# A graph layer whose relu stays in its PSUM bank, and VectorE adds the old nodes from there

## The chip, the cores and the metric

One core of a Trainium2 chip. The metric is the device time of one execution in microseconds (us), the median of three runs. TensorE multiplies, VectorE and ScalarE work element by element, GpSimd issues the gathers, SyncE the plain transfers.

## The reference

Input: 50,000 nodes of 128 features and 50,000 edges, sorted by destination. First an attention layer over the edges and two layer norms, then three message layers, then a residual and a layer norm:

```python
for l in range(3):
    m = relu(concatenate([x[dst], x[src]], axis=-1) @ psi_w[l] + psi_b[l])
    agg = segment_sum(m, dst, num_segments=n) * inv_deg
    x = relu(concatenate([x, agg], axis=-1) @ phi_w[l] + phi_b[l]) + x
return x @ dp_w + dp_b
```

All of it is float32.

## The kernel before

The program has a stage that lays out the edges and makes a table, a stage for the attention layer, and one stage for each of the three message layers (layers 0, 1 and 2 here). Only the last three are touched.

A message layer goes through the nodes in 118 batches of 424. Features lie on the partitions, nodes along the row. For a batch i:

- SyncE loads the old node values `xt_b` (128x424, one of 6 buffers) and a row of slot numbers `dl_b`.
- GpSimd issues four indirect DMAs of 128 rows each into `rows_b` (one of 6 buffers, line 1383). They fetch the source rows of the batch's edges from a table in DRAM. The indices stand in `idx_b`, which VectorE copies six batches ahead (line 1401). Each group of four waits for its indices and for the buffer.
- TensorE multiplies the node windows by psi_dst (line 1478, 4 products); VectorE adds the bias and writes `z_b` (1588); TensorE spreads them to the edge slots with a one-hot matrix `to_slot` (line 1486, made by VectorE in line 1391); VectorE adds the gathered rows, `pre_b` (1605); ScalarE takes the relu, `m_b` (1551); TensorE sums the messages into the nodes with `to_node` (line 1494, made by VectorE in 1599); ScalarE copies the sums to `agg_b` (1543).
- Then the update. TensorE writes `phi_x` and `phi_agg` products into PSUM bank 1 (lines 1501 and 1502). ScalarE adds the bias, takes the relu and writes `relu_b`, a single SBUF tile (1547). VectorE adds `relu_b` and `xt_b` into `xnew_b` (1619). In layers 0 and 1 TensorE multiplies `xnew_b` by the next layer's psi_src (1513) and ScalarE copies the result to `yrow_b`, which goes to DRAM as the next gather table; `xnew_b` itself is also written to DRAM. In layer 2 TensorE multiplies by dp (1510), VectorE adds the residual (`fsum`, 1583), TensorE transposes (1522), and the layer norm follows: `bn_stats` (1593), `bn_aggr` into `fmv` (1612), ScalarE's logarithm and exponential `flog` and `frstd` (1560, 1562), `fshift` on VectorE (1577), and the scaled rows (1537).

Every engine runs the same loop over batches, with the steps of a batch shifted against each other: in iteration i TensorE does step 1478 of batch i, 1486 of i-1, 1494 of i-2, 1501 and 1502 of i-3, 1510 or 1513 of i-4. The order inside an iteration is the order of the program text; an engine goes on only when its semaphores are reached. Six iterations make a turn of the hardware loop. The queues are in order on every engine.

VectorE's order in an iteration of layers 0 and 1 is `to_slot`, `z_b`, `to_node` (4 instructions), `pre_b`, `idx_b`, `xnew_b`. In layer 2 it is `fshift`, `fsum`, `to_slot`, `z_b`, `bn_stats` (4), `to_node` (4), `pre_b`, `idx_b`, `bn_aggr` (4), `xnew_b`. ScalarE's order in layers 0 and 1 is `agg_b`, `relu_b`, `m_b`, `yrow_b`; in layer 2 it is the scaled rows (4), `agg_b`, `relu_b`, `m_b`, `flog`, `frstd`.

Two waits guard the update's buffers. ScalarE's relu waits until VectorE has added the batch before (`g_xnew`), since `relu_b` is single. TensorE's product into bank 1 waits until the relu of the batch before has read the bank (`g_relu`).

Of the kernel before, what the change touches and what calls it, by code (L numbers as in the profile page):

```python
# [25 lines left out]
ALU = mybir.AluOpType  # L26
ACT = mybir.ActivationFunctionType
# [4 lines left out]
D = 128  # L32
# [4 lines left out]
BN = 424  # L37
# [8 lines left out]
UNROLL = 6  # L46
# [75 lines left out]
def wait(eng, sem, value):  # L122

    if not isinstance(value, int) or value > 0:
        eng.wait_ge(sem, value)


def gnn_kernel(nc, xT, x, dst_heads, dst_raw, edge_cuts, src_flat, dst_pad, w_src, w_dst, attn, w_out, b_out, gamma, beta, norm_cols,
               psi_dst, psi_src, psi_b, phi_x, phi_agg, phi_b, dp_w, dp_b, out):
    ctx = ExitStack()  # L130
    with ctx:
        scope = [ctx]

        def sb(name, shape, dt=FP32):
            return scope[-1].enter_context(nc.sbuf_tensor(name, shape, dt))
# [40 lines left out]
        phi_b_col = sb("phi_b_col", [D, LAYERS])  # L176
# [1235 lines left out]
        pre_b = sb("pre_b", [SLOTS, 2, K * D])  # L1412
        m_b = sb("m_b", [SLOTS, 2, K * D])
        agg_b = sb("agg_b", [D, 2, BN])
        relu_b = sb("relu_b", [D, BN])
        xnew_b = sb("xnew_b", [D, UNROLL, BN])
        yrow_b = sb("yrow_b", [CP, UNROLL, CT, D])
        x1_b = sb("x1_b", [D, 3, BN])
# [49 lines left out]
        def layer_tensor(pe, l):  # L1468
            base, ins, turns = l * BATCHES, uses(UNROLL, l), uses(UNROLL, l)
            last_layer = l == LAYERS - 1  # L1470

            def body(i):
                j, k, q, y = i.back(1), i.back(2), i.back(3), i.back(4)
                if i.live():
                    pe.wait_ge(x_in[i.slot(UNROLL)], (i.use(UNROLL, 1) + ins[i.slot(UNROLL)]) * 16)
                    wait(pe, g_zev, i.n(base))
                    for b in range(K):
                        last = nc.tensor.matmul(wide[0][:, b * D:(b + 1) * D], xt_b[:, i.slot(UNROLL), FROM[b]:FROM[b] + WIN],  # L1478
                                                psi_dst_s[:, l, :], start=True, stop=True)
                    last.then_inc(g_z, 1)  # L1480
                if j.live():
                    pe.wait_ge(g_zev, j.n(base + 1))
                    pe.wait_ge(g_slot1h, j.n(base + 1))
                    wait(pe, g_pre, j.n(base))
                    for b in range(K):
                        last = nc.tensor.matmul(wide[1][:, b * D:(b + 1) * D], to_slot[:, j.slot(2), b * SLOTS:(b + 1) * SLOTS],  # L1486
                                                z_b[:, j.slot(2), b * D:(b + 1) * D], start=True, stop=True)
                    last.then_inc(g_u, 1)
                if k.live():
                    pe.wait_ge(g_m, k.n(base + 1))  # L1490
                    pe.wait_ge(g_node1h, k.n(base + 1))
                    wait(pe, g_aggev, k.n(base))
                    for b in range(K):
                        last = nc.tensor.matmul(bank[0][:, FROM[b]:FROM[b] + WIN], m_b[:, k.slot(2), b * D:(b + 1) * D],  # L1494
                                                to_node[:, k.slot(2), b, :], start=b == 0, stop=b == K - 1,
                                                skip_group_check=True)
                    last.then_inc(g_agg, 1)
                if q.live():
                    pe.wait_ge(g_aggev, q.n(base + 1))
                    wait(pe, g_relu, q.n(base))  # L1500
                    nc.tensor.matmul(bank[1][:, 0:BN], phi_x_s[:, l, :], xt_b[:, q.slot(UNROLL), :], start=True, stop=False)  # L1501
                    nc.tensor.matmul(bank[1][:, 0:BN], phi_agg_s[:, l, :], agg_b[:, q.slot(2), :], start=False, stop=True).then_inc(g_q, 1)  # L1502
                if y.live():

                    pe.wait_ge(g_xnew, y.n(base + 1))
                    if last_layer:
                        wait(pe, f_sum, y.n(-1))
                    wait(pe, g_yev, y.n(base - 1) if not last_layer else base)
                if y.live() and last_layer:
                    nc.tensor.matmul(bank[2 + y.slot(2)][:, 0:BN], dp_s[:], xnew_b[:, y.slot(UNROLL), :], start=True, stop=True).then_inc(g_y, 1)  # L1510
                elif y.live():
                    for c in range(CT):
                        last = nc.tensor.matmul(bank[2 + y.slot(2)][0:CP, c * D:(c + 1) * D], xnew_b[:, y.slot(UNROLL), c * CP:(c + 1) * CP],  # L1513
                                                psi_src_s[:, l + 1, :], start=True, stop=True)
                    last.then_inc(g_y, 1)
                t = i.back(5)
                if last_layer and t.live():

                    pe.wait_ge(f_sum, t.n(1))
                    wait(pe, g_yev, t.n(base - 1) if not t.fixed or t.n() >= 2 else base)  # L1520
                    for c in range(CT):
                        last = nc.tensor.transpose(bank[6 + t.slot(2)][0:CP, c * D:(c + 1) * D], fsum[:, t.slot(2), c * CP:(c + 1) * CP], ident[:])
                    last.then_inc(f_rows, 1)
            walk(pe, body, BATCHES, 5 if last_layer else 4)

        def layer_scalar(act, l):
            base, ins, turns = l * BATCHES, uses(UNROLL, l), uses(UNROLL, l)
            last_layer = l == LAYERS - 1

            def body(i):  # L1530
                j, k, q, y = i.back(1), i.back(2), i.back(3), i.back(4)
                f, g = i.back(6), i.back(7)
                if last_layer and g.live():
                    act.wait_ge(f_sh, g.n(1))
                    wait(act, g_yo[g.slot(UNROLL)], (g.use(UNROLL) + turns[g.slot(UNROLL)]) * 16 * len(PARTS))
                    for c in range(CT):
                        last = nc.scalar.activation(yrow_b[:, g.slot(UNROLL), c, :], bank[6 + g.slot(2)][0:CP, c * D:(c + 1) * D], ACT.Identity,  # L1537
                                                    bias=fshift[:, g.slot(2), c:c + 1], scale=frstd[:, g.slot(2), c:c + 1])
                    last.then_inc(g_yev, 1)
                if k.live():  # L1540
                    act.wait_ge(g_agg, k.n(base + 1))
                    wait(act, g_q, k.n(base - 1))
                    nc.scalar.copy(agg_b[:, k.slot(2), :], bank[0][:, 0:BN]).then_inc(g_aggev, 1)  # L1543
                if q.live():
                    act.wait_ge(g_q, q.n(base + 1))
                    wait(act, g_xnew, q.n(base))
                    nc.scalar.activation(relu_b[:], bank[1][:, 0:BN], ACT.Relu, bias=phi_b_col[:, l:l + 1]).then_inc(g_relu, 1)  # L1547
                if j.live():
                    act.wait_ge(g_pre, j.n(base + 1))
                    wait(act, g_agg, j.n(base - 1))  # L1550
                    nc.scalar.activation(m_b[:, j.slot(2), :], pre_b[:, j.slot(2), :], ACT.Relu).then_inc(g_m, 1)  # L1551
                if y.live() and not last_layer:
                    act.wait_ge(g_y, y.n(base + 1))
                    wait(act, g_yo[y.slot(UNROLL)], (y.use(UNROLL) + turns[y.slot(UNROLL)]) * 16 * len(PARTS))
                    nc.scalar.copy(yrow_b[:, y.slot(UNROLL), :, :].rearrange("p c d -> p (c d)"), bank[2 + y.slot(2)][0:CP, :]).then_inc(g_yev, 1)
                if last_layer and f.live():

                    act.wait_ge(f_mv, f.n(1))
                    wait(act, f_rstd, f.n())
                    nc.scalar.activation(flog[:].unsqueeze(2), fmv[:, f.slot(2), :, 1:2], ACT.Ln, bias=eps_col[0:CP, 0:1]).then_inc(f_log, 1)  # L1560
                    act.wait_ge(f_log, f.n(1))
                    nc.scalar.activation(frstd[:, f.slot(2), :], flog[:], ACT.Exp, scale=-0.5).then_inc(f_rstd, 1)
            walk(act, body, BATCHES, 7 if last_layer else 4)

        def layer_vector(dve, l):
            base, ins, turns = l * BATCHES, uses(UNROLL, l), uses(UNROLL, l)
            last_layer = l == LAYERS - 1
            v = nc.vector
            first_indices(g_idx)

            def body(i):
# [42 lines left out]
                if q.live():  # L1614
                    dve.wait_ge(g_relu, q.n(base + 1))
                    if not last_layer:
                        wait(dve, cols_out[q.slot(UNROLL)], (q.use(UNROLL) + ins[q.slot(UNROLL)]) * 16)
                    wait(dve, g_y, q.n(base + 1 - UNROLL) if not q.fixed or q.n() >= UNROLL else base)
                    v.tensor_tensor(xnew_b[:, q.slot(UNROLL), :], relu_b[:], xt_b[:, q.slot(UNROLL), :], ALU.add).then_inc(g_xnew, 1)  # L1619
            walk(dve, body, BATCHES, 7 if last_layer else 3, reach=UNROLL - 1, short=1)  # L1620

        with nc.Block() as block:
# [134 lines left out]
```

## Time and profile before

| | us |
|---|---|
| median of three runs | 3026.9 |
| lowest and highest | 3024.21, 3031.26 |
| the profiled execution, own time | 3025.45 |
| its span | 3023.6 |
| layer 0, from 1128 to 1742 | 614 |
| layer 1, from 1742 to 2360 | 618 |
| layer 2, from 2360 to the end | 663.6 |

The mean granted TensorE clock is 0.982 of full speed. Times in rows are counted from the span's start. The busy share of an engine is an average; a stage is read by the wait that ends last in it. A matmul's end in the profile is modelled, so the distance between the starts of two groups tells more than a group's length.

### The profile page before, as it was taken

What the parts mean: (1) busy time and instruction counts of PE and PEld (TensorE: products, weight loads), DVE (VectorE), ACT (ScalarE), POOL (GpSimd) and SP (SyncE); (2) the same over time, 40 slices, a digit from 0 to 9 for tenths busy, and PEclk for the clock granted to TensorE, in tenths of its full rate; (3) what the DMA queues carried; (4) which work ended last, traced back from release to release, by engine and by line L of the source; (5) the groups of instructions that cost most, each with busy time, mean ns of one, the idle gap of its engine ahead of it and who ended that gap; (6) DMA issues with size and microseconds to landing.
All of it is one profiled execution on the core that took longest, in us unless ns stands there. A gap on an engine that the chain in (4) does not pass through costs nothing.

```text
span 3023.6 us, 70042 instructions
## 1 busy us (share of the span) xinstructions
PE 2847.1 (94%) x18353; PEld 2300.6 (76%) x18353; DVE 2224.7 (74%) x5843; ACT 1720.1 (57%) x3463; POOL 1884.4 (62%) x1901
## 2 busy tenths in 40 slices
PE   5859999999999979999999989999999899999998
PEld 5656777777777748888888878888888677777776
DVE  5238878888888846766666656666666699999998
ACT  2437877878788753444444434444444366666666
POOL 1057645555555107777777667777777677777774
PEclk9979999999999999999999999999999999999999
DMA  8975655555555327878888778878788678877876
GB/s 261 374 232 156 177 157 162 166 161 165 162 162 168 108 75 228 236 230 227 232 230 229 207 211 232 230 228 230 229 228 228 184 219 218 218 218 218 218 217 166
DMA packets 552629, 619.56 MB, mean 205 GB/s; under 512 B 70803, under 2 KB 445129, under 8 KB 552371
## 3 DMA queue, kind: packets, MB, share of 16 engines
q1 hardware_dynamic: 438808, 467.67, 51.7%
q0 software_dynamic: 61936, 124.72, 17.0%
q10 hardware_dynamic: 51744, 25.70, 2.9%
q8 instruction: 40, 0.66, 0.1%
q14 instruction: 101, 0.82, 0.1%
HBM read 411.58 MB, written 206.21 MB: 204 GB/s over the span
## 4 chain that ended last, share of the span: by engine, by line
PE 37%; POOL 34%; issue 16%; DMA 6%; ACT 4%; DVE 1%; POOLq 1%; SPq 1%; ACTq 0%; DVEq 0%
POOL rows_b L1383 33%; DMA hs_table<-hs_out 4%; PE bank L984 3%; PE bank L1003 3%; PE bank L995 3%; PE bank L1486 3%; PE bank L1009 3%; PE bank L1013 3%; PE bank L989 3%; PE bank L985 3%; PE bank L1494 3%; PE bank L1478 2%; PE bank L1501 2%; PE bank L1502 2%; PE bank L1510 2%
## 5 line engine op out<-in xcount | busy, mean ns | idle before, releaser
L1383 POOL DMA_INDIRECT rows_b<-y_table,idx_b x1416 | 1405.2, 992 | 593.4 <-issue 404.5
L966 POOL DMA_INDIRECT frows_b<-hs_table,fidx_b x472 | 469.7, 995 | 473.9 <-DVE fpre_b L1161 228.7
L1605 DVE TENSOR_TENSOR pre_b<-bank,rows_b 128x512 f32<-128x512 f32 x354 | 244.1, 690 | 291.8 <-issue 184.1
L1478 PE MATMUL bank<-psi_dst_s,xt_b 128*128 128x128 f32 x2832 | 381.8, 279 | 30.3 <-DMA xt_b<-xT 16.2
L1486 PE MATMUL bank<-z_b,to_slot 128*128 128x128 f32 x2832 | 388.8, 281 | 21.9 <-DVE pre_b L1605 20.2
L1543 ACT COPY agg_b<-bank 128x424 f32<-128x424 f32 x354 | 182.4, 515 | 393.8 <-PE bank L1494 391.6
L1599 DVE TENSOR_SCALAR to_node<-iota_row,dloc_c,invdeg_c 128x128 f32<-128x128 f32 x1416 | 397.3, 361 | 0.0
L1551 ACT ACTIVATE m_b<-pre_b 128x512 f32<-128x512 f32 x354 | 222.2, 628 | 272.9 <-DVE pre_b L1605 271.5
L1494 PE MATMUL bank<-to_node,m_b 128*128 128x128 f32 x2832 | 374.4, 275 | 2.1 <-ACT m_b L1551 2.1
L1478 PEld LDWEIGHTS bank<-psi_dst_s,xt_b 128*128 128x128 f32 x2832 | 351.1, 195 | 33.0 <-issue 27.5
L1486 PEld LDWEIGHTS bank<-z_b,to_slot 128*128 128x128 f32 x2832 | 346.8, 193 | 35.9 <-issue 23.3
L1547 ACT ACTIVATE relu_b<-bank,phi_b_col 128x424 f32<-128x424 f32 x354 | 217.1, 613 | 257.2 <-PE bank L1502 257.1
L1494 PEld LDWEIGHTS bank<-to_node,m_b 128*128 128x128 f32 x2832 | 344.7, 192 | 2.8 <-ACT m_b L1551 2.8
L1501 PE MATMUL bank<-xt_b,phi_x_s 128*128 128x424 f32 x708 | 310.7, 521 | 0.0
L1502 PE MATMUL bank<-agg_b,phi_agg_s 128*128 128x424 f32 x708 | 309.7, 519 | 0.0
L1513 PEld LDWEIGHTS bank<-psi_src_s,xnew_b 128*106 128x106 f32 x1888 | 235.6, 172 | 83.1 <-issue 81.8
L1619 DVE TENSOR_TENSOR xnew_b<-relu_b,xt_b 128x424 f32<-128x424 f32 x354 | 209.2, 591 | 108.2 <-ACT relu_b L1547 88.8
L1588 DVE TENSOR_TENSOR z_b<-bank,psi_b_bc 128x512 f32<-128x512 f32 x354 | 242.2, 684 | 7.1 <-PE bank L1478 2.6
L1513 PE MATMUL bank<-psi_src_s,xnew_b 128*106 128x128 f32 x1888 | 244.9, 273 | 0.9 <-DVE xnew_b L1619 0.9
L1502 PEld LDWEIGHTS bank<-agg_b,phi_agg_s 128*128 128x128 f32 x708 | 134.5, 190 | 117.3 <-issue 117.3
L1537 ACT ACTIVATE yrow_b<-bank,fshift,frstd 106x128 f32<-106x128 f32 x472 | 177.3, 456 | 32.0 <-DVE fshift L1577 32.0
L1391 DVE TENSOR_SCALAR to_slot<-dl_b,iota_col 128x512 f32<-128x512 f32 x354 | 178.5, 504 | 21.8 <-DMA dl_b<-dloc_d 21.5
(157 smaller groups left out, 4647.1 us busy)
## 6 DMA issues: line engine op xcount, KB each, us to landing
dl_b<-dloc_d SPq DMA_DIRECT2D x354, 256.0 KB
xt_b<-xT SPq DMA_DIRECT2D x354, 212.0 KB
xT<-xnew_b SPq DMA_DIRECT2D x236, 212.0 KB
y_table<-yrow_b SPq DMA_DIRECT2D x236, 192.0 KB
fdl_b<-dloc_d SPq DMA_DIRECT2D x118, 256.0 KB
xt_in<-in_xT SPq DMA_DIRECT2D x98, 256.0 KB, 4.8
hs_table<-hs_out ACTq DMA_DIRECT2D x98, 256.0 KB, 6.8
fx_b<-in_xT SPq DMA_DIRECT2D x118, 212.0 KB, 3.1
```

What stands on the lines that cost most here:

```text
L966: nc.gpsimd.indirect_dma_start(frows_b[:, i.slot(AHEAD), k, :], None, hs_table, bass.IndirectOffsetOnAxis(ap=fidx_b[:, i.slot(AHEAD), k:k ...
L1383: nc.gpsimd.indirect_dma_start(rows_b[:, i.slot(UNROLL), k, :], None, table, bass.IndirectOffsetOnAxis(ap=idx_b[:, i.slot(UNROLL), k:k + 1 ...
L1478: last = nc.tensor.matmul(wide[0][:, b * D:(b + 1) * D], xt_b[:, i.slot(UNROLL), FROM[b]:FROM[b] + WIN], psi_dst_s[:, l, :], start=True, s ...
L1486: last = nc.tensor.matmul(wide[1][:, b * D:(b + 1) * D], to_slot[:, j.slot(2), b * SLOTS:(b + 1) * SLOTS], z_b[:, j.slot(2), b * D:(b + 1) ...
L1494: last = nc.tensor.matmul(bank[0][:, FROM[b]:FROM[b] + WIN], m_b[:, k.slot(2), b * D:(b + 1) * D], to_node[:, k.slot(2), b, :], start=b == ...
L1501: nc.tensor.matmul(bank[1][:, 0:BN], phi_x_s[:, l, :], xt_b[:, q.slot(UNROLL), :], start=True, stop=False)
L1502: nc.tensor.matmul(bank[1][:, 0:BN], phi_agg_s[:, l, :], agg_b[:, q.slot(2), :], start=False, stop=True).then_inc(g_q, 1)
L1513: last = nc.tensor.matmul(bank[2 + y.slot(2)][0:CP, c * D:(c + 1) * D], xnew_b[:, y.slot(UNROLL), c * CP:(c + 1) * CP], psi_src_s[:, l + 1 ...
L1551: nc.scalar.activation(m_b[:, j.slot(2), :], pre_b[:, j.slot(2), :], ACT.Relu).then_inc(g_m, 1)
L1588: v.tensor_tensor(z_b[:, i.slot(2), :].rearrange("p (k d) -> p k d", k=K), wide[0][:, 0:BS].rearrange("p (k d) -> p k d", k=K), psi_b_bc[: ...
L1599: last = v.tensor_scalar(to_node[:, j.slot(2), b, :], iota_row[:], dloc_c[:, bass.ds(j.n(0, K) + b, 1)], invdeg_c[:, bass.ds(j.n(0, K) + b ...
L1605: v.tensor_tensor(pre_b[:, j.slot(2), :], wide[1][:, 0:K * D], rows_b[:, j.slot(UNROLL), :, :].rearrange("p k d -> p (k d)"), ALU.add).the ...
```

## The change

`relu_b` is gone. ScalarE's relu reads bank 1 and writes its result back to the same place in bank 1. VectorE's add takes that as its first operand, so one of its operands now lies in PSUM and one in SBUF. ScalarE's relu no longer waits for VectorE; TensorE's next product into bank 1 now waits for VectorE's add of the batch before (`g_xnew`) and not for the relu (`g_relu`).

```diff
-        relu_b = sb("relu_b", [D, BN])
...
                 if q.live():
                     pe.wait_ge(g_aggev, q.n(base + 1))
-                    wait(pe, g_relu, q.n(base))
+                    wait(pe, g_xnew, q.n(base))
...
                 if q.live():
                     act.wait_ge(g_q, q.n(base + 1))
-                    wait(act, g_xnew, q.n(base))
-                    nc.scalar.activation(relu_b[:], bank[1][:, 0:BN], ACT.Relu, bias=phi_b_col[:, l:l + 1]).then_inc(g_relu, 1)
+                    nc.scalar.activation(bank[1][:, 0:BN], bank[1][:, 0:BN], ACT.Relu, bias=phi_b_col[:, l:l + 1]).then_inc(g_relu, 1)
...
-                    v.tensor_tensor(xnew_b[:, q.slot(UNROLL), :], relu_b[:], xt_b[:, q.slot(UNROLL), :], ALU.add).then_inc(g_xnew, 1)
+                    v.tensor_tensor(xnew_b[:, q.slot(UNROLL), :], bank[1][:, 0:BN], xt_b[:, q.slot(UNROLL), :], ALU.add).then_inc(g_xnew, 1)
```

## Rows read from the trace of the kernel before

**Rows 1.** The windows view: each engine's busy time in the three layers.

```profile
1128.00:1742.00 614.00, 595.99 (x4248) 511.64 (x4248) 404.55 (x1057) 256.60 (x472) 456.56 (x472) 0.99 0.79 226
1742.00:2360.00 618.00, 597.64 (x4248) 512.82 (x4248) 405.54 (x1057) 257.10 (x472) 458.81 (x472) 0.99 0.78 225
2360.00:3023.60 663.60, 640.63 (x4012) 507.23 (x4012) 600.66 (x2237) 418.56 (x1062) 489.79 (x472) 0.98 0.77 210
```

**Rows 2.** The chain of work, 1800 to 2300 us (layer 1), by line.

```profile
by line: POOL rows_b L1383 73.4%; issue 24.8%; POOLq L125 0.5%; POOLq L1380 0.5%; POOLq L115 0.4%; POOLq L210 0.3%
```

**Rows 3.** The gathers of that window: duration in ns, least, median, most.

```profile
L1383 POOL DMA_INDIRECT rows_b<-y_table,idx_b x391: 940/944/1373, 1799.7 to 2299.1; - x196
```

**Rows 4.** Timeline in layer 0: start, us, engine, operation, idle before it.

```profile
1258.54 1.06 PE L1478 MATMUL bank<-psi_dst_s,xt_b 128*128 128x128 f32 x8
1258.60 0.60 DVE L1619 TENSOR_TENSOR xnew_b<-relu_b,xt_b 128x424 f32<-128x424 f32 x1 [1.46 <-ACT relu_b L1547]
1258.66 1.37 POOL L1383 DMA_INDIRECT rows_b<-y_table,idx_b  x1 [0.30 <-issue]
...
1261.22 0.88 PE L1501 MATMUL bank<-xt_b,phi_x_s 128*128 128x424 f32 x2
...
1263.52 0.72 PE L1478 MATMUL bank<-psi_dst_s,xt_b 128*128 128x128 f32 x5
```

**Rows 5.** Timeline in layer 1: the same two instructions, the last such pair of that layer.

```profile
2286.07 0.59 DVE L1619 TENSOR_TENSOR xnew_b<-relu_b,xt_b 128x424 f32<-128x424 f32 x1
...
2286.27 1.21 POOL L1383 DMA_INDIRECT rows_b<-y_table,idx_b  x1 [0.30 <-issue]
```

**Rows 6.** Timeline in layer 0: a gather that starts under `to_slot`.

```profile
1289.00 0.48 DVE L1391 TENSOR_SCALAR to_slot<-dl_b,iota_col 128x512 f32<-128x512 f32 x1
1289.12 1.17 POOL L1383 DMA_INDIRECT rows_b<-y_table,idx_b  x1 [0.30 <-issue]
```

**Rows 7.** The chain of work, 2420 to 2950 us (layer 2), by line.

```profile
by line: PE bank L1486 16.0%; PE bank L1494 13.8%; PE bank L1478 13.7%; PE bank L1501 11.0%; PE bank L1502 11.0%; PE bank L1510 11.0%; POOL rows_b L1383 10.0%; PE bank L1522 6.7%; issue 4.2%; DMA rows_b<-y_table,idx_b 0.8%; DVE pre_b L1605 
```

**Rows 8.** Waits, 2420 to 2950 us: us in total, times, longest.

```profile
DVE fshift L1577 <- ACT frstd L1562: 27.5, 98, 0.3
...
DVE pre_b L1605 <- DMA rows_b<-y_table,idx_b: 0.2, 1, 0.2
```

**Rows 9.** Timeline in layer 2: one iteration on VectorE and what lies beside it.

```profile
2694.42 0.68 DVE L1605 TENSOR_TENSOR pre_b<-bank,rows_b 128x512 f32<-128x512 f32 x1
...
2695.38 0.56 DVE L1619 TENSOR_TENSOR xnew_b<-relu_b,xt_b 128x424 f32<-128x424 f32 x1
2695.44 1.32 POOL L1383 DMA_INDIRECT rows_b<-y_table,idx_b  x1 [0.30 <-DVE idx_b L1401]
...
2696.22 0.16 DVE L1577 SCALAR_TENSOR_TENSOR fshift<-fmv,frstd 106x4 f32<-106x4 f32 x1 [0.28 <-ACT frstd L1562]
...
2696.99 0.53 DVE L1391 TENSOR_SCALAR to_slot<-dl_b,iota_col 128x512 f32<-128x512 f32 x1
2697.06 0.94 POOL L1383 DMA_INDIRECT rows_b<-y_table,idx_b  x1 [0.30 <-issue]
2697.11 0.88 PE L1501 MATMUL bank<-xt_b,phi_x_s 128*128 128x424 f32 x2
```

**Rows 10.** Costliest groups: busy us, mean ns, idle before and what ended it.

```profile
L1605 DVE TENSOR_TENSOR pre_b<-bank,rows_b 128x512 f32<-128x512 f32 x354 | 244.1, 690 | 291.8 <-issue 184.1
...
L1547 ACT ACTIVATE relu_b<-bank,phi_b_col 128x424 f32<-128x424 f32 x354 | 217.1, 613 | 257.2 <-PE bank L1502 257.1
...
L1619 DVE TENSOR_TENSOR xnew_b<-relu_b,xt_b 128x424 f32<-128x424 f32 x354 | 209.2, 591 | 108.2 <-ACT relu_b L1547 88.8
```

**Rows 11.** The same grouping with shapes apart: a sum of two SBUF tiles.

```profile
L1109 DVE TENSOR_TENSOR fmsg_b<-frows_b,alpha 128x512 f32<-128x512 f32 x118 | 80.9, 686 | 8.4 <-issue 8.4
```

**Rows 12.** Timeline in layer 1: a `to_slot` that starts late under a gather.

```profile
2055.34 0.94 POOL L1383 DMA_INDIRECT rows_b<-y_table,idx_b  x1 [0.30 <-issue]
...
2055.89 0.64 DVE L1391 TENSOR_SCALAR to_slot<-dl_b,iota_col 128x512 f32<-128x512 f32 x1
```

## Prediction, made before the changed kernel ran

> **What bounds the kernel now.** I read the windows of the three message layers first, since the change touches nothing else: TensorE is busy for 596 to 641 us of each, and GpSimd for 457, 459 and 490 [rows 1]. That does not say who leads, because the 0.30 us between two gathers are not counted as busy. The chain of work does: in the middle of layer 1 it runs through GpSimd's gathers and the gaps between them alone, 73.4% and 24.8% [rows 2]. The gathers follow each other without any other wait, and so their own length sets these layers. In layer 0 they take 456.56 us, and with 472 gaps of 0.30 us 598 of the layer's 614. An undisturbed gather takes 0.94 us (least 940 ns, median 944), yet the longest takes 1373 ns [rows 3]. At 0.943 us each, 472 gathers would take 445.1 us; so layers 0 and 1 hold 11.5 and 13.7 us of lengthened gathers.
>
> TensorE comes close behind. It repeats its work every 4.98 us when nothing stops it (1258.54 to 1263.52) [rows 4], which is 588 us for 118 batches. GpSimd without any lengthened gather would need 472 x 1.243 = 587 us. So a shorter gather pays in layers 0 and 1, but not below TensorE's 588 us, and against GpSimd's present 598 and 600 that leaves 10 to 12 us a layer.
>
> Layer 2 is another case. Its chain is given to TensorE [rows 7], with 10% on gathers, but VectorE and ScalarE are what closes the circle: VectorE does not wait for gathered rows (0.2 us in all), and in all 98 batches of the window it waits 0.28 us for ScalarE's `frstd` after `xnew_b` [rows 8, 9]. The path is `pre_b`, `m_b`, `flog`, `frstd`, `fshift`, `fsum`, `to_slot`, `z_b`, `bn_stats`, `to_node`, `pre_b`. `xnew_b` lies beside it with that 0.28 us to spare.
>
> **What lengthens a gather.** In layer 0 `xnew_b` starts at 1258.60 and ends at 1259.20. A gather that starts at 1258.66 takes 1.37 us, 0.43 more than undisturbed [rows 4]. In layer 1 `xnew_b` runs from 2286.07 to 2286.66; the gather at 2286.27 takes 1.21 us, 0.27 more [rows 5]. In both the extra is what `xnew_b` still had to run, less about 0.11 us. Going through the timelines of both layers I count 46 gathers that start under `xnew_b` and are lengthened (the two shown are the first and the last): 19 in layer 0 by 5.1 us in sum, and 27 in layer 1 by 6.9 us. Gathers that start under `pre_b` or `z_b`, which take one operand from PSUM, are not lengthened by them. The rest of the excess stands beside `to_slot` (0.48 us, a gather starting under it at 1289.12 takes 1.17) [rows 6] and `to_node`. So I read it as VectorE holding something that a gather needs at its start, when both of VectorE's tile operands lie in SBUF, or in the one-operand forms `to_slot` and `to_node`. The new `xnew_b` has one operand in PSUM, as `pre_b` has.
>
> **The change part by part.**
> 1. VectorE's add, PSUM and SBUF in place of SBUF twice. No row has the 128x424 add with a PSUM operand; the nearest pair is 128x512: 690 ns with PSUM [rows 10] against 686 ns for two SBUF tiles [rows 11]. I take the difference, +4 ns on today's 591 [rows 10]. Below stands 690 x 424/512 = 571 ns (20 less), above the wide one's own 690 (99 more). Any of these hides: in layers 0 and 1 VectorE is busy for 405 of 614 us [rows 1], in layer 2 the 0.28 us cover it [rows 9]. Without cover the 4 ns would cost 354 x 0.004 = 1.4 us, the 99 ns 35 us. The Trainium skill speaks against the change here: its page VectorE: DVE Perf Modes, in the section on the TRN2 errata, gives a PSUM source 120 cycles of fixed cost and an SBUF source 58, at 0.96 GHz 65 ns more. By it the sum would be 0.065 x 118 = 7.7 us more of VectorE's time in layer 2, hidden in the same way. The trace's pair of rows has 4 ns and disagrees with it.
> 2. ScalarE's relu, written to PSUM. The trace has no ScalarE write to PSUM. From below: 0 more than 613 ns [rows 10], and no reason excludes a gain. From above: reading and writing one bank could take turns and double the relu, 0.61 us more. Even that is covered in layers 0 and 1: `xnew_b` would end at 1259.81, and its user on TensorE, the next product into bank 1, starts at 1261.22; `m_b`, which ScalarE does behind the relu, would be done by about 1258.60 + 0.61 + 0.7 = 1259.9, and line 1494 comes two groups behind 1258.54, at 1260.3 (three groups take 2.68 us, 0.89 each) [rows 4]. In layer 2 `xnew_b` has no idle time before it at all in the waits, so its relu is done early. Gain and loss both end as slack; I take 0.
> 3. The waits. Relu no longer waits for the add before; it had been waiting for TensorE's product throughout (257.1 of 257.2 us) [rows 10], so nothing is won. TensorE's product into bank 1 now waits for the add. It comes 1261.22 - 1259.20 = 2.0 us after the add's end in layer 0 [rows 4] and 2697.11 - 2695.94 = 1.17 us after it in layer 2 [rows 9]. Queued behind it are lines 1502 and 1510 or 1513 and then the next batch. When rows come late, `pre_b` is late and the add with it, but TensorE must then wait for `pre_b` (line 1486) and `m_b` (1494) first and has two groups of 0.89 us to do before it reaches 1501, while the add ends some 0.8 us after `pre_b`. Cost 0; the bound above is 118 x 3 waits of a few tens of ns, some 5 us, if that cover were gone.
> 4. The gathers. The 12.0 us of layers 0 and 1 go. They do not go whole: a gather that is no longer held starts the next one at another place, and some of those will fall under `to_slot` or `to_node`. These two account for the remaining 6.4 us in layer 0 and 6.8 in layer 1; a quarter more is 3 us. So 9 us. Bounds: nothing (all given back, or TensorE takes over) and 14 us (the clashes with `to_slot` thin out too).
> 5. Layer 2. GpSimd's gathers there hold 490 - 445 = 44.7 us of excess [rows 1], most of it under `xnew_b` (the gather at 2695.44 takes 1.32) [rows 9]. VectorE does not wait for them, so their shortening is not worth anything by itself. But it shifts the next gather from 2697.06 to 2696.68, ahead of `to_slot` at 2696.99. Today that `to_slot` starts just ahead of the gather and takes 0.53 us in place of 0.48 [rows 9]; this occurs in about half of the batches. 59 x 0.05 = 3 us, of which I take 2. Bounds 0 and 4.
>
> Sum: 9 + 2 = 11 us from the profiled execution's 3025.5 gives 3014.5. That execution lies 1.4 us under the median of the runs, so on the median 3016.
>
> **The rivals.**
> A. The gathers do not get shorter, or their gain is taken by something else. For it: TensorE is only 10 us behind, and gathered rows arrive unevenly, so TensorE has stalls that it can't make up in 0 to 0.1 us a batch. Against: in both layers it still keeps up with GpSimd. Time 3024 to 3030, no change. A rule would lead here too: that an add of two tiles keeps off GpSimd's issuing of DMAs altogether. The 46 gathers speak against it. The Trainium skill, SBUF: State Buffer, section Who interferes with whom, infers that such an add takes only the shared read side while making descriptors needs the write side; the same section says that two SBUF inputs contend with a GpSimd instruction that reads SBUF, and an indirect gather reads its indices there. By the first the time would be 3027, by the second my forecast; the trace sides with the second.
> B. Slower: in layer 2 the gathers come to lie so that `to_slot` starts about 0.55 us after a gather's start. Such a `to_slot` takes 0.64 us against 0.48 [rows 12], and it is on the path of layer 2. In all batches this costs 118 x 0.16 = 19 us; against 9 us won in layers 0 and 1 it gives 3036. It decides from 57 batches on (9 / 0.16). Against it: the group's first gather waits for `idx_b` and starts at 2695.44, the second would start at 2696.68, and `to_slot` at 2696.99 comes 0.31 us behind it [rows 9].
> C. A larger gain: the gathers settle into places without clashes, 11.5 + 13.7 us less and 4 in layer 2, bounded by TensorE to some 20 us: 3007.
>
> **How the numbers follow.** Forecast 0.52, A 0.27, B 0.11, C 0.10. The forecast's own range is 3010 to 3021, A's 3021 to 3030. The range 3008 to 3029 leaves out most of B and part of C, and so holds 8 in 10. Within 0.2% (6 us, about what a measurement of this kernel can tell from no change) is 3021 to 3033. Faster: C and the forecast, less a small part of it that falls short: 0.60. Within: A and that part: 0.29. Slower: 0.11.
>
> **What would show it.** Layers 0 and 1 shorter by 3 to 7 us each, GpSimd busy for some 452 us in each; no gather lengthened that starts under `xnew_b`; `xnew_b` at 595 to 600 ns; relu near 613 ns; no wait of line 1501 for `xnew_b`. Layer 2: gathers some 460 us busy, group starts that wait for `idx_b`, `to_slot` at 0.48 throughout, the layer 0 to 4 us shorter. Wrong if `to_slot` in layer 2 shows 0.6, if line 1486 waits for `pre_b` more often, or if the gathers stay at 457 us.

## The result and the profile after

| | before | after |
|---|---|---|
| median of seven runs, us | 3024.26 | 3013.70 |
| lowest and highest | 3019.94, 3031.26 | 3009.77, 3019.81 |
| ratio, 95% interval | | 0.9965, 0.9954 to 0.9976 |
| the profiled execution, own time and span | 3025.45, 3023.6 | 3019.81, 3017.9 |

The change makes the kernel 10.6 us faster, 0.35%. A ratio, here and below, need not be the quotient of the two medians. The two profiled executions lie only 5.6 us apart, the one of after being the slowest of its seven, so the stages are compared one by one. Each layer is taken from its first gather to the first gather of the next:

| | before | after | difference |
|---|---|---|---|
| ahead of layer 0 (same code) | 1129.4 | 1132.4 | +2.9 |
| layer 0 | 616.0 | 611.9 | -4.1 |
| layer 1 | 618.2 | 613.6 | -4.6 |
| layer 2 | 659.9 | 660.0 | +0.1 |

The part ahead of layer 0 is not touched by the change; over twelve profiles of kernels with this same part it lies between 1124.9 and 1132.4 us. So 8.7 us are won in layers 0 and 1, and nothing in layer 2.

The windows view after, with the columns of [rows 1]; GpSimd's busy time is the last one with a count:

```profile
1132.00:1744.00 612.00, 594.90 (x4248) 511.99 (x4248) 407.52 (x1057) 253.32 (x472) 451.67 (x472) 0.99 0.78 227
1744.00:2358.00 614.00, 596.04 (x4248) 512.38 (x4248) 405.79 (x1057) 255.17 (x472) 453.11 (x473) 0.99 0.79 226
2358.00:3017.90 659.90, 639.77 (x4012) 505.72 (x4012) 601.71 (x2236) 416.67 (x1062) 457.45 (x472) 0.99 0.77 211
```

GpSimd is busy for 4.9 and 5.7 us less in layers 0 and 1, and for 32 us less in layer 2. In the first two this moves the end of the layer by nearly as much. In layer 2 it moves nothing: the waits of that layer, 2420 to 2950 us, hold no row of an engine that waits for a gather.

The chain of layer 1, in the middle of the layer, still lies wholly with the gathers and their gaps, as in [rows 2]:

```profile
by line: POOL rows_b L1383 73.1%; issue 25.2%; POOLq L125 0.5%; POOLq L1380 0.5%; POOLq L115 0.4%; POOLq L210 0.3%
```

The costliest groups, as in [rows 10], now read:

```profile
L1383 POOL DMA_INDIRECT rows_b<-y_table,idx_b x1416 | 1362.2, 962 | 608.2 <-issue 416.0
...
L1545 ACT ACTIVATE bank<-bank,phi_b_col 128x424 f32<-128x424 f32 x354 | 208.2, 588 | 260.2 <-PE bank L1501 260.1
...
L1617 DVE TENSOR_TENSOR xnew_b<-bank,xt_b 128x424 f32<-128x424 f32 x354 | 207.7, 587 | 139.0 <-ACT bank L1545 137.2
```

The add takes 587 ns against 591, the relu that writes PSUM 588 ns against 613 for the one that wrote SBUF. Neither is what the time came from, as the experiments show.

The timeline of layer 0 has the same meeting as [rows 4], `xnew_b` starting just ahead of a gather:

```profile
1322.27 0.60 DVE L1617 TENSOR_TENSOR xnew_b<-bank,xt_b 128x424 f32<-128x424 f32 x1 [1.49 <-ACT bank L1545]
1322.30 0.94 POOL L1383 DMA_INDIRECT rows_b<-y_table,idx_b  x1 [0.30 <-issue]
```

Before, a gather that started 0.06 us behind `xnew_b` took 1.37 us; this one starts 0.03 us behind it and takes 0.94. Not all such gathers stay clean. Ten microseconds later the same pair is followed by `to_slot`:

```profile
1332.23 0.60 DVE L1617 TENSOR_TENSOR xnew_b<-bank,xt_b 128x424 f32<-128x424 f32 x1 [1.44 <-ACT bank L1545]
1332.30 1.05 POOL L1383 DMA_INDIRECT rows_b<-y_table,idx_b  x1 [0.30 <-issue]
...
1332.75 0.48 DVE L1391 TENSOR_SCALAR to_slot<-dl_b,iota_col 128x512 f32<-128x512 f32 x1
```

The extra 0.11 us here belongs to `to_slot`, which starts 0.45 us into the gather. That is read from the pattern here; experiment 7 shows it. The gathers of layers 0 and 1 together, least, median and most in ns (most before: 1373, as in [rows 3]):

```profile
L1383 POOL DMA_INDIRECT rows_b<-y_table,idx_b x944: 941/947/1197, 1132.4 to 2340.0; - x189
```

In all, 13 gathers of layers 0 and 1 that start under `xnew_b` are still lengthened, by 1.0 us in sum; before it was 46 by 12.0 us. Each of the 13 has a `to_slot` that starts 0.37 to 0.47 us into it, so none is left that the new add alone lengthens.

### The profile page after: what moved, and what is told of

Same layout as the page of the kernel before. It is cut to its first block, busy times and chain, and to the rows that moved or that the text cites. A ratio compares the mean times of both kernels' runs of the same rounds, so it can differ in the third digit from the quotient of the medians.

```text
span 3017.9 us, 69689 instructions
## 1 busy us (share of the span) xinstructions
PE 2844.9 (94%) x18353; PEld 2300.3 (76%) x18353; DVE 2229.2 (74%) x5843; ACT 1714.1 (57%) x3463; POOL 1848.7 (61%) x1901
## 4 chain that ended last, share of the span: by engine, by line
POOL 31%; PE 24%; issue 21%; DVE 10%; DMA 5%; ACT 5%; DVEq 1%; POOLq 1%; SPq 1%; ACTq 0%
POOL rows_b L1383 30%; DMA hs_table<-hs_out 4%; PE bank L984 3%; PE bank L1003 3%; DVE fstats L1591 3%; PE bank L995 3%; DVE to_node L1597 3%; PE bank L1013 3%; PE bank L1009 3%; PE bank L989 3%; PE bank L985 3%; DVE pre_b L1603 2%; POOL frows_b L966 1%; ACT fatt_b L1091 1%; ACT rs_b L1087 1%
## 5 line engine op out<-in xcount | busy, mean ns | idle before, releaser
L1383 POOL DMA_INDIRECT rows_b<-y_table,idx_b x1416 | 1362.2, 962 | 608.2 <-issue 416.0
L966 POOL DMA_INDIRECT frows_b<-hs_table,fidx_b x472 | 476.9, 1010 | 466.2 <-DVE fpre_b L1161 222.4
L1477 PE MATMUL bank<-psi_dst_s,xt_b 128*128 128x128 f32 x2832 | 381.7, 279 | 29.7 <-DMA xt_b<-xT 14.5
L1477 PEld LDWEIGHTS bank<-psi_dst_s,xt_b 128*128 128x128 f32 x2832 | 351.0, 195 | 32.4 <-issue 27.7
L1545 ACT ACTIVATE bank<-bank,phi_b_col 128x424 f32<-128x424 f32 x354 | 208.2, 588 | 260.2 <-PE bank L1501 260.1
L1617 DVE TENSOR_TENSOR xnew_b<-bank,xt_b 128x424 f32<-128x424 f32 x354 | 207.7, 587 | 139.0 <-ACT bank L1545 137.2
L1586 DVE TENSOR_TENSOR z_b<-bank,psi_b_bc 128x512 f32<-128x512 f32 x354 | 242.8, 686 | 10.6 <-PE bank L1477 4.6
L1536 ACT ACTIVATE yrow_b<-bank,fshift,frstd 106x128 f32<-106x128 f32 x472 | 177.7, 457 | 32.5 <-DVE fshift L1575 32.3
```

What stands on the lines that cost most here:

```text
L966: nc.gpsimd.indirect_dma_start(frows_b[:, i.slot(AHEAD), k, :], None, hs_table, bass.IndirectOffsetOnAxis(ap=fidx_b[:, i.slot(AHEAD), k:k ...
L1383: nc.gpsimd.indirect_dma_start(rows_b[:, i.slot(UNROLL), k, :], None, table, bass.IndirectOffsetOnAxis(ap=idx_b[:, i.slot(UNROLL), k:k + 1 ...
L1586: v.tensor_tensor(z_b[:, i.slot(2), :].rearrange("p (k d) -> p k d", k=K), wide[0][:, 0:BS].rearrange("p (k d) -> p k d", k=K), psi_b_bc[: ...
```

## Experiments

Each kernel ran beside the kernel before on the same chip. Layer times are again from first gather to first gather. GpSimd's busy time is the number in front of the count in each row below; the windows begin at a layer's first gather, to the nearest microsecond or so.

**1. The change in layers 0 and 1 alone.**

```diff
+                    held = bank[1][:, 0:BN] if not last_layer else relu_b[:]
+                    nc.scalar.activation(held, bank[1][:, 0:BN], ACT.Relu, ...)
...
+                    v.tensor_tensor(xnew_b[:, q.slot(UNROLL), :], held, xt_b[:, q.slot(UNROLL), :], ALU.add)
```

> The change in layers 0 and 1 alone; layer 2 keeps the relu in SBUF (the waits are the new ones in all layers). Theory (the gathers of layers 0 and 1 set their time, and VectorE's add of two SBUF tiles lengthens them): layers 0 and 1 shorter by 4 to 5 us each, as with the whole change, layer 2 as in the kernel before (660 us, a batch every 5.405 us, to_slot 0.500 us in the mean), 8 to 12 us faster in all, as fast as the whole change or a little faster. Rival (part of the gain comes from layer 2 or from elsewhere): at most 5 us faster.

Measured: ratio 0.9945 (0.9930 to 0.9961). Layers 613.9, 612.6 and 659.5 us.

```profile
1124.00:1738.00 614.00, 453.59 (x472) 0.99 0.80 226
1738.00:2351.00 613.00, 452.31 (x472) 0.99 0.80 227
2351.00:3010.80 659.80, 489.00 (x472) 0.98 0.77 211
```

The whole gain is there with layer 2 left as it was, GpSimd's 489 us included. The rival falls. Batches with a `to_slot` above 0.6 us number 1 in layer 2, as before.

**2. The change in layer 2 alone** (the same edit with `last_layer`).

> The change in layer 2 alone. Theory: layers 0 and 1 as before (616 and 618 us), no change of the time within 3 us, since what the shorter gathers free is not waited for and to_slot now meets gathers at every phase: gathers of layer 2 busy for some 458 us in place of 490, to_slot 0.51 to 0.53 us in the mean, a batch every 5.43 us over most of the layer. Rival (the prediction's step 5: the shift clears to_slot): 2 to 4 us faster, to_slot 0.48.

Measured: ratio 1.0000 (0.9990 to 1.0011). Layers 620.0, 622.4 and 660.1 us.

```profile
1129.00:1749.00 620.00, 459.73 (x472) 0.99 0.79 224
1749.00:2372.00 623.00, 462.31 (x472) 0.99 0.78 223
2372.00:3032.40 660.40, 457.10 (x472) 0.98 0.78 210
```

GpSimd has 32 us less to do in layer 2, and the layer is as long as ever. (The interval alone, 3 us to either side, would not tell the 2 us of step 5 from nothing; the layer's own time, 660.1 us against 659.5 and 659.0 in experiments 1 and 3 with the old add in it, shows no gain.) `to_slot` takes 0.512 us in the mean between 2400 and 2900 us, against 0.503 in the first experiment, where the add of layer 2 is the old one, and 18 batches of the layer have it above 0.6:

```profile
L1391 DVE TENSOR_SCALAR to_slot<-dl_b,iota_col 128x512 f32<-128x512 f32 x92 | 47.1, 512 | 0.0
```

The prediction's step 5 falls here.

**3. The waits alone, `relu_b` in SBUF.**

```diff
-                    wait(pe, g_relu, q.n(base))
+                    wait(pe, g_xnew, q.n(base))
...
-                    wait(act, g_xnew, q.n(base))
```

> The waits alone are moved: TensorE's product into bank 1 waits for VectorE's add, ScalarE's relu waits for the product only, but relu_b stays an SBUF tile. Theory: as the kernel before, within 0.2% (6 us), gathers in layers 0 and 1 busy for 456 to 459 us, relu 613 ns. Rival (the waits brought the gain): 8 to 12 us faster.

Measured: ratio 1.0008 (0.9995 to 1.0021). Layers 620.1, 617.9 and 659.0 us, GpSimd busy for 459.6 and 457.4 us in the first two.

```profile
L1547 ACT ACTIVATE relu_b<-bank,phi_b_col 128x424 f32<-128x424 f32 x354 | 217.1, 613 | 260.2 <-PE bank L1502 260.1
L1620 DVE TENSOR_TENSOR xnew_b<-relu_b,xt_b 128x424 f32<-128x424 f32 x354 | 208.1, 588 | 97.5 <-ACT relu_b L1547 81.6
```

The waits bring no gain: the interval runs from 1.5 us faster to 6.4 us slower. The relu is back at 613 ns, so the 25 ns come from where it writes. The add, still of two SBUF tiles, takes 588 ns, so the step from 591 to 587 ns is not the work of its operand in PSUM. This profile and that of experiment 2 also give the old layers 0 and 1 four times on that chip: 617.9 to 622.4 us. With the new add the profiles of experiments 1 and 6 have 612.4 to 614.8. That is 6.7 us less a layer in the mean, 13.4 us for the two.

**4 and 5. One add more a batch in layers 0 and 1, from SBUF twice or from PSUM and SBUF.** Nothing reads the tile that it writes.

```diff
+                    if not last_layer:
+                        v.tensor_tensor(relu_b[:], xt_b[:, q.slot(UNROLL), :], xt_b[:, q.slot(UNROLL), :], ALU.add)
```

In the other kernel the first operand is `bank[1][:, 0:BN]`.

> The whole change, and in layers 0 and 1 VectorE does one add more a batch, right ahead of xnew_b: xt_b + xt_b, two SBUF operands, into a tile that nothing reads. Theory (an add of two SBUF tiles holds up a gather that starts under it): the gathers of layers 0 and 1 are lengthened under the added instruction by 5 to 7 us a layer, GpSimd busy for 457 to 460 us, both layers back at 616 to 621 us, the gain of the change in them gone or more than gone. Rival (VectorE's or TensorE's time is what counts, or the gain is from shorter PSUM access): the same time as with the added PSUM add.

> The same added instruction with one operand in PSUM: bank 1 + xt_b, into a tile that nothing reads, in layers 0 and 1. Theory: the gathers stay as short as with the change, 452 to 454 us a layer, and both layers stay at 611 to 615 us, since VectorE has the room. Rival (any more work of VectorE costs): both layers 616 us or more.

Measured: with SBUF twice, median 3021.48 us, ratio 0.9984 (0.9975 to 0.9994), layers 614.2, 614.5 and 661.6. With PSUM, median 3009.92 us, ratio 0.9951 (0.9936 to 0.9966), layers 608.9, 609.6 and 661.1. Beside them on the same chip the kernel before had 3027.20 us, and the changed kernel itself 3009.01 us, ratio 0.9949 (0.9933 to 0.9965), layers 608.2, 610.8 and 659.4.

```profile
1130.00:1744.00 614.00, 453.36 (x472) 0.99 0.79 226
1744.00:2359.00 615.00, 453.73 (x472) 0.99 0.79 226
```

```profile
1128.00:1737.00 609.00, 448.16 (x472) 0.99 0.80 228
1737.00:2347.00 610.00, 448.48 (x473) 0.99 0.80 228
```

The same instruction in the same place costs 11.6 us more with both operands in SBUF than with one in PSUM (by the medians; 10.2 us in the two layers of the profiles), and with one in PSUM it costs nothing that can be told. The timeline of the first of the two shows where:

```profile
1366.82 0.60 DVE L1619 TENSOR_TENSOR relu_b<-xt_b 128x424 f32<-128x424 f32 x1 [0.56 <-ACT bank L1546]
1366.88 1.36 POOL L1383 DMA_INDIRECT rows_b<-y_table,idx_b  x1 [0.30 <-issue]
```

This is [rows 4] again, caused by an add that has no part in the result. 36 gathers of the two layers are lengthened under it, by 6.5 us in sum; with the PSUM form none is. Those that start under `to_slot` and `to_node` are lengthened by 8.1 us in place of 4.8, as the gathers now start at other places. My sizes were too high: 3.2 us a layer under the added instruction where 5 to 7 were expected, and layers at 614 us where 616 to 621 were. This chip was quicker with gathers altogether: the changed kernel held GpSimd for 448.4 and 451.2 us in these layers, against 451.7 and 453.1 in the first profile.

**6. The whole change, GpSimd in layer 2 at most three batches ahead.**

```diff
-            wait(pool, used, i.n(base + 1 - UNROLL) if not i.fixed or i.n() >= UNROLL else 0)
+            wait(pool, used, i.n(base + 1 - lead) if not i.fixed or i.n() >= lead else 0)
```

> The whole change, and in layer 2 GpSimd may be at most 3 batches ahead of pre_b in place of 6, so that its group of gathers starts at a fixed place behind pre_b from the fourth batch on. Theory (layer 2 loses what it could win because the gathers drift through all places against to_slot until the buffers are full): to_slot 0.48 us throughout, a batch every 5.35 to 5.39 us, layer 2 some 4 to 8 us shorter than with the change (652 to 656 us), 15 to 19 us faster than before in all. Rival (the drift is no cause, or a shorter lead makes gathered rows late): layer 2 at 660 us or more, VectorE waiting for rows.

Measured: ratio 0.9951 (0.9935 to 0.9967). Layer 2 takes 658.9 us and a batch of it 5.391 us, against 5.416 with the change and 5.401 before (from the 13th to the 109th `pre_b`). `to_slot` takes 0.495 us in the mean over the layer, against 0.511 and 0.499. The direction is as expected and the size is not: 1 us in place of 4 to 8, and the total can't be told from the change's. The shorter lead halves the bad meetings (`to_slot` above 0.6 us in 10 batches in place of 20), but there is little to win: in the stretches without any, six batches take 32.3 us, 5.38 each, against 32.4 before. The start of `fsum` comes 0.13 to 0.29 us behind that of `fshift`, in a fixed pattern over the six batches of a loop turn, before and after alike. What sets that, and whether it is what holds a batch at 5.38 us, was not tried.

**7 and 8. The one-hot matrices of layers 0 and 1 with an operand in PSUM as well; then the same with the shorter lead.** Banks 6 and 7 are idle in these layers and hold a row and a column of numbers.

```diff
+                nc.vector.tensor_tensor(to_slot[:, i.slot(2), :], dl_b[:, i.slot(3), :], bank[7][:, 0:1].broadcast_to([WIN, BS]),
+                                        ALU.is_equal).then_inc(made, 1)
...
+                v.tensor_copy(bank[7][:, 0:1], iota_col[:, 0:1]).then_inc(rows_there, 1)
+                v.tensor_copy(bank[6][:, 0:128], iota_row[:]).then_inc(rows_there, 1)
...
+            row = iota_row[:] if last_layer else bank[6][:, 0:128]
...
-                        last = v.tensor_scalar(to_node[:, j.slot(2), b, :], iota_row[:], dloc_c[...
+                        last = v.tensor_scalar(to_node[:, j.slot(2), b, :], row, dloc_c[...
```

> The whole change, and in layers 0 and 1 the two one-hot matrices are made with one operand in PSUM too: to_slot as a compare of dl_b with a column of slot numbers that stands in bank 7, to_node from a row of node numbers that stands in bank 6 (both banks are idle in these layers). Theory (what lengthens a gather is any VectorE instruction that takes the second way into SBUF, to_slot and to_node included): no gather of layers 0 and 1 is lengthened, GpSimd busy for 445 to 447 us in each, to_slot 0.69 us in place of 0.48 to 0.64, both layers 604 to 610 us, 3 to 10 us faster than the change alone. Rival (TensorE, with 588 us, already sets these layers, or longer VectorE work costs as much): layers at 610 us or more.

> The same, and in layer 2 GpSimd at most 3 batches ahead. Theory: layers 0 and 1 as in the kernel with the one-hots from PSUM, layer 2 at 658 to 660 us as with the shorter lead alone; 1 us faster than without it, not to be told apart. Rival: the layers ahead change where layer 2 starts and its time moves by more than 2 us.

Measured: median 3001.82 us, ratio 0.9916 (0.9901 to 0.9932), layers 605.0, 605.5 and 660.0. With the shorter lead 2999.47 us, ratio 0.9912 (0.9893 to 0.9931), layers 605.4, 605.6 and 658.5. Beside them the kernel before had 3027.99 us, and the changed kernel 3013.25 us, ratio 0.9950 (0.9934 to 0.9966), layers 609.8, 612.7 and 660.2. So the first of them is 11 us faster than the change and the two are not to be told apart.

```profile
1129.00:1734.00 605.00, 445.42 (x472) 0.99 0.79 230
1734.00:2339.50 605.50, 445.40 (x472) 0.99 0.80 229
```

The gathers of both layers together (least, median and most in ns), and `to_slot` in the two forms that this kernel has:

```profile
L1384 POOL DMA_INDIRECT rows_b<-y_table,idx_b x944: 940/944/958, 1129.0 to 2322.1; - x189
```

```profile
L1393 DVE TENSOR_TENSOR to_slot<-dl_b,bank x236: 672/679/690, 1136.4 to 2317.2; 128x512 f32<-128x512 f32 x118
L1396 DVE TENSOR_SCALAR to_slot<-dl_b,iota_col x118: 475/478/703, 2343.4 to 2969.4; 128x512 f32<-128x512 f32 x118
```

The longest of 944 gathers takes 958 ns; in [rows 3] the longest of 391 took 1373. `to_slot` is 0.2 us longer and the kernel is faster, because VectorE has the time in these layers and GpSimd has not. That no gather is long any more, under `to_slot` and `to_node` as well as under `xnew_b`, settles which instructions lengthened them. The chain of layer 1, 1800 to 2300 us, is still that of the gathers:

```profile
by line: POOL rows_b L1384 72.9%; issue 25.5%; POOLq L125 0.5%; POOLq L1381 0.5%; POOLq L115 0.4%; POOLq L211 0.4%
```

## Why the prediction was right, and where it was not

**What bounds the layers:** held. Layers 0 and 1 end with the gathers, and layer 2 does not (experiments 1, 2, 4, 7). TensorE's 588 us was taken for the next limit, beside 587 for GpSimd. With every gather at 0.944 us GpSimd needs 589 us from first to last, and in experiment 7 the chain remains its own, so no run shows whether TensorE's figure is a limit. The other 16 us of a layer lie behind the last gather, where the last batches drain, and in the start of the next.

**Step 1, the add:** +4 ns were taken, -4 ns came, and experiment 3 has 588 ns with two SBUF operands, so the operand in PSUM costs or gains nothing that can be told. Of the two figures that stood against each other the page's 65 ns does not appear in the trace (Trainium skill, VectorE: DVE Perf Modes, the section on the TRN2 errata): 587 ns with PSUM against 591.

**Step 2, the relu:** 0 was taken for its price; it is 25 ns shorter. The Trainium skill has this in ScalarE: Activation LUTs, under Step-by-step: what each stage is for: a ScalarE write to PSUM is quicker than one to SBUF. The trace agrees, 588 against 613 ns, and experiment 3 puts it down to the place written. It lies beside the path.

**Step 3, the waits:** held, within what experiment 3 can tell (1.0008, 0.9995 to 1.0021). Line 1500, the old 1501, waits for `xnew_b` three times in the whole run, 1.3 us in sum.

**Step 4, the gathers:** the mechanism held, the size only roughly, and one inner term had the wrong sign. 9 us were forecast for the two layers and 8.7 were measured. Of the 12.0 us under `xnew_b` 11.0 went. The give-back of 3 us to `to_slot` and `to_node` did not come: their part is 4.4 and 6.4 us now, where the profile before has 5.9 and 6.5 when counted in the same way (each gather more than 20 ns above 0.943). In experiments 1 and 6, too, it is lower than with the old add in experiments 2 and 3 (11.3 and 12.9 us for the two layers against 16.5 and 14.5), so these meetings thin out rather than grow. Against that stood an undisturbed gather of 947 ns in this profile and not 944, which is 1.4 us a layer. In the two later profiles of the same kernel it was 944 again, with layers of 608 to 613 us. So the agreement to 0.3 us is luck: the profiles of experiments 1, 2, 3 and 6 give 13.4 us for the same two layers. The agreement of the totals, 11 us forecast and 10.6 measured, is luck in part as well. 2 of the 11 us were to come from layer 2 and did not, and the other two comparisons of the changed kernel, beside experiments 4 and 5 and beside 7 and 8, have ratios of 0.9949 and 0.9950, which is some 15 us. The rule of rival A, that an add of two tiles does not touch GpSimd's issuing of DMAs, is refuted for gathers by experiments 4 and 5; the second sentence of the same section, on two SBUF inputs against a GpSimd instruction that reads SBUF, is borne out (Trainium skill, SBUF: State Buffer, Who interferes with whom). The same section says that one-operand instructions of the kind of `to_slot` can contend too; experiment 7 has that, with no long gather left once they take an operand from PSUM.

**Step 5, layer 2:** missed; 2 us were taken and none came. The failing step is that the group of gathers would go on starting at a fixed place behind `idx_b`. Shorter gathers make GpSimd faster than the layer, and with six buffers it does not wait but runs ahead a little with each batch, so its starts drift through all places against VectorE. In the kernel before, a group of gathers starts 8 to 10 us ahead of the `pre_b` that uses it, all through the layer. After, this grows from 8.6 us at batch 10 to 30.9 at batch 80, where the buffers are used up, and then stays there. The chain of work after, between 2420 and 2950 us, is no longer given to TensorE as in [rows 7]:

```profile
by line: issue 32.1%; DVE fstats L1591 15.4%; DVE to_node L1597 13.8%; DVE pre_b L1603 11.1%; ACT flog L1558 5.2%; ACT frstd L1560 3.8%; DVEq L1597 3.1%; DVE to_slot L1391 2.6%; POOL rows_b L1383 2.4%; DVE z_b L1586 2.2%; DVE fsum L1581 1.2
```

and of GpSimd's gaps there only some wait for anything (compare [rows 8] for the form):

```profile
POOL rows_b L1383 <- issue: 111.2, 351, 1.9
...
DVE fshift L1575 <- ACT frstd L1560: 27.7, 98, 0.3
...
POOL rows_b L1383 <- DVE idx_b L1401: 19.5, 43, 0.8
POOL rows_b L1383 <- DVE pre_b L1603: 4.3, 14, 0.3
```

On the way it passes the place that rival B named:

```profile
2609.03 0.95 POOL L1383 DMA_INDIRECT rows_b<-y_table,idx_b  x1 [0.31 <-issue]
2609.59 0.63 DVE L1391 TENSOR_SCALAR to_slot<-dl_b,iota_col 128x512 f32<-128x512 f32 x1
```

`to_slot` starts 0.56 us into the gather and takes 0.63 us, as in [rows 12]. 20 of the 118 batches have it above 0.6, 19 of them during the drift; before it was one. The prediction had named a `to_slot` of 0.6 us in layer 2 as a sign that it was wrong, and there it is. In the kernel before, GpSimd and VectorE kept one pace: from the 25th to the 97th batch both take 5.405 us a batch (after: 5.175 against 5.420), GpSimd has no gap beyond its 0.30 us, the pattern repeats every six batches, and `to_slot` stays below 0.54 us. Experiments 1 and 3, with the old add in layer 2, show this pace as well and experiment 2 the drift, so what decides between them is the change in layer 2 itself. So rival B did occur, in a sixth of the batches and not in all. Between the 13th and the 109th batch, 78 batches without such a `to_slot` take 5.387 us each, a little less than the 5.401 before; the 18 with one take 5.541. The second ate what the first had won. Experiment 6 takes a part of the loss away again.

**Rivals:** A fell (experiments 1, 4, 5), B came in part (above), C did not come with this change. Experiment 7 has the layers without any long gather that C spoke of, at 26 us in place of C's 20; they needed `to_slot` and `to_node` changed too.

## What to carry to other kernels

Where GpSimd's gathers set the time, look at each VectorE instruction that a gather starts under. In these runs two SBUF tiles, or a one-operand SBUF form like `to_slot` and `to_node`, lengthened it (in layers 0 and 1 up to 1.37 us in place of 0.94); one operand in PSUM did not, even where the instruction itself became longer. The other way round, where GpSimd is not what ends last, as in layer 2 here, shorter gathers won nothing, and they unlocked two engines that had settled into a harmless rhythm. Ask how many buffers the freed engine has to run ahead, before assuming that it keeps its place.

## What the runs showed of the hardware that was not expected

- A gather is lengthened by what the VectorE instruction still has to run when the gather starts, less about 0.12 us, not by the whole of it: 0.43 for 0.54 left, 0.27 for 0.39 [rows 4, 5]. With an operand in PSUM in every such instruction it is nothing (experiment 7: 944 gathers, 940 to 958 ns).
- It goes both ways for `to_slot`. Started 0.49 to 0.70 us into a gather it is itself held up: after the change it takes 702 ns when started at 0.49, 630 at 0.56, 611 at 0.58 and 490 at 0.70, against 478. Started 0.37 to 0.47 us into one, it keeps its 478 ns and lengthens the gather by 0.02 to 0.13 us.
- ScalarE reads and writes one bank in the same instruction without loss here, 588 ns for 424 columns against 613 into SBUF.
- The compare with one of its two operands in PSUM takes 679 ns for 512 columns, against 478 for the form with one operand (experiment 7).
